# A predicated copy for the inverse's first level, and the next tile's rows ahead of the weights

**Profiler page.** One profiled execution on the slowest core, in us unless ns is written; L12 is line 12 of the kernel. 1 busy time (PEld: TensorE's weight loads), 2 busy tenths in 40 slices (PEclk: granted clock), 3 DMA queues, 4 the chain that ended last, 5 costly groups with the idle time before them and its releaser, 6 DMA issues. The chain is left out here.

```text
span 5692.0 us, 152497 instructions
## 1 busy us (share of the span) xinstructions
PE 4832.8 (85%) x50692; PEld 4188.1 (74%) x50692; DVE 3876.0 (68%) x10067; ACT 3659.1 (64%) x9026; POOL 1047.9 (18%) x975
## 2 busy tenths in 40 slices
PE   1999999899999999999999998999999765788882
PEld 0788788788887878888788787787877654676772
DVE  3788787787877878777787777887777522333335
ACT  2777777777777777777777777777777511444441
POOL 2122222222222222222222222211111013000004
PEclk6999999999999999999999999999999897898896
DMA  5222222222222222222222222221222132554443
GB/s 193 60 65 65 64 64 66 73 69 64 64 65 64 76 66 64 64 64 67 72 68 64 64 65 75 63 51 51 51 54 57 33 98 93 178 185 163 171 177 124
DMA packets 322339, 474.76 MB, mean 83 GB/s; under 512 B 85888, under 2 KB 267136, under 8 KB 302720
## 3 DMA queue, kind: packets, MB, share of 16 engines
q1 hardware_dynamic: 304784, 436.99, 26.2%
q0 software_dynamic: 6144, 16.79, 0.9%
q10 hardware_dynamic: 10608, 10.23, 0.5%
HBM read 351.96 MB, written 107.75 MB: 81 GB/s over the span
## 5 line engine op out<-in xcount | busy, mean ns | idle before, releaser
L1077 DVE SCALAR_TENSOR_TENSOR conv_acc<-bank,c_cur,conv_acc 128x256 f32<-128x256 f32 x2688 | 1284.3, 478 | 25.8 <-ACT conv_acc L894 5.7
L606 PE MATMUL bank<-x_cur,w_cur 128*128 128x259 f16 (+1 forms) x6144 | 896.2, 284 | 69.7 <-DMA g_cur<-g_parts 66.8
L951 ACT ACTIVATE inv<-bank 128x256 f16<-128x256 f32 x1536 | 605.7, 394 | 279.4 <-PE bank L701 257.9
L606 PEld LDWEIGHTS bank<-x_cur,w_cur 128*128 128x128 f16 (+1 forms) x6144 | 610.1, 105 | 154.4 <-DMA g_cur<-g_parts 67.7
L1133 DVE CAST_PREDICATED xs_lev<-mask,bank 128x256 f16<-128x256 uint16 x1536 | 658.2, 428 | 40.2 <-PE bank L690 3.8
L956 ACT ACTIVATE invt<-bank 128x256 f16<-128x256 f32 x1536 | 605.8, 394 | 13.9 <-PE bank L713 0.2
L749 PE MATMUL bank<-state,kq_t 128*128 128x128 f32 x2048 | 504.4, 330 | 121.2 <-issue 83.6
L1238 POOL TENSOR_TENSOR squares<-kq_t 128x1024 f32<-128x1024 f32 x128 | 242.4, 1894 | 1919.8 <-ACT kq_t L906 1919.8
L1146 DVE SCALAR_TENSOR_TENSOR state<-state,t_cur,bank 128x128 f32<-128x128 f32 x1024 | 352.7, 344 | 271.3 <-PE bank L771 266.9
L1140 DVE SCALAR_TENSOR_TENSOR rhs<-bank,t_cur,v_rows 128x128 f32<-128x128 f32 x1024 | 353.0, 345 | 268.6 <-issue 154.5
L894 ACT ACTIVATE conv_acc<-bank,c_cur 128x256 f32<-128x256 f32 x896 | 420.9, 470 | 173.8 <-PE bank L606 173.4
(11 more groups left out here) (242 smaller groups left out, 11455.1 us busy)
## 6 DMA issues: line engine op xcount, KB each, us to landing
w_cur<-w_parts_scratch SPq DMA_DIRECT2D x128, 1024.0 KB, 6.8
ew<-e_parts_scratch SPq DMA_DIRECT2D x117, 896.0 KB, 5.5
x_cur<-x_parts_scratch SPq DMA_DIRECT2D x128, 259.0 KB, 7.1
x_slots<-no_rows SPq DMA_DIRECT2D x128, 256.0 KB, 6.4
e_parts_scratch<-e_pair SPq DMA_DIRECT2D x96, 224.0 KB, 2.9
y_scratch<-y_buf SPq DMA_DIRECT2D x128, 128.0 KB, 2.3
y_in<-y_scratch SPq DMA_DIRECT2D x32, 512.0 KB
rows<-x_slots SPq DMA_DIRECT2D x39, 256.0 KB, 5.0
```

Of the source, the lines that this page charges most:

```text
L606: last = mm(bank[c % 2][:, 0:PW], w_cur[res][:, wp, k, c * P:(c + 1) * P].bitcast(BF16 if wp else F16), x_cur[res][:, xp, k, 0:PW].bitcast ...
L951: a(half(inv[g][:], l, 0), packed(halves(bank[4 + g]), l), ACT.Copy).then_inc(t_kept, 1)
L1077: v.scalar_tensor_tensor(acc, bank[c % 2][:, i:i + TB], c_cur[res][:, c, i:i + 1], acc, ALU.mult, ALU.add).then_inc(tap_step if i < TAPS - ...
```

**Old kernel.**

| what | value |
|---|---|
| the profiled execution's own time | 5693.82 us |
| its span | 5692.0 us |
| PE / DVE / ACT busy | 4832.8 / 3876.0 / 3659.1 us |
| granted TensorE clock, mean of the span | 0.919 |
| head loop, 2000 to 3000 us: PE busy / DVE busy / granted clock | 918.64 us / 786.17 us / 0.95 |
| expert tiles, 4900 to 5100 us: PE busy / granted clock / DMA share | 167.42 us / 0.94 / 0.51 |
| L1109, first op of level 0 (DVE), min / median / max | 410 / 826 / 1177 ns |
| L1112, second op of level 0 (DVE), min / median / max | 424 / 841 / 1262 ns |
| L956, `keep_tt` (ACT), 128x256, mean | 394 ns |
| rows of a tile, median from issue to landing | 5.0 us |

**Task.**

```python
def step(S, inp):                       # one token; nh = 3, h = 8 heads, d = 128
    qt, kt, vt, bt, gt = inp
    S = S * jnp.exp(gt)[..., None, None]
    for i in range(nh):
        ki, vi, bi = (kt[:, :, i], vt[:, :, i], bt[:, :, i])
        kS = jnp.einsum('bhd,bhde->bhe', ki, S)
        S = S + bi[..., None, None] * (ki[..., None] * (vi - kS)[:, :, None, :])
    o = jnp.einsum('bhd,bhde->bhe', qt, S)
    return (S, o)
...
def step(acc, p):                       # one of E = 8 experts; F = 816, D = 256
    uw, ub, gw, gb, dw, db, w = p
    h = jax.nn.silu((xf @ gw.T + gb) * (xf @ uw.T + ub))
    return (acc + w[:, None] * (h @ dw.T + db), None)
```

**Change tried.** The first level of the inverse is the identity plus the masked half of the system. Before, two DVE operations over 128x512 wrote it into `invt`. Now a second buffer `first` holds the identity from the start, and one `copy_predicated` writes the masked entries of its later half (128x256). As `first` isn't `invt`, level 1's `tt` product is taken over all 128 columns of a unit and its eviction writes all of `invt` (128x512). In the expert half the rows of tile j + 1 are issued ahead of the bias and the weights of tile j.

```diff
@@ -398,6 +398,7 @@
             inv = [sb(f"inv{g}", [P, 4, P], F16) for g in range(2)]
             invt = [sb(f"invt{g}", [P, 4, P], F16) for g in range(2)]
             xs = [sb(f"xs{g}", [P, 4, P], F16) for g in range(2)]
+            first = [sb(f"first{g}", [P, 4, P], F16) for g in range(2)]
             xs_lev = [[sb(f"xs_lev{g}_{l}", [P, 4, P], F16) for l in range(1, LEVELS)] for g in range(2)]
             mask4 = sb("mask4", [P, LEVELS - 1, 4, P], F16)
             sv = sb("sv", [P, UN], F32)
@@ -676,7 +677,7 @@
                         @skip(sb_)
                         def turn0(g):
                             pe.wait_ge(l0_made, 2 * nb + g + 1)
-                            turn_units(g, invt[g]).then_inc(l0_turned, 1)
+                            turn_units(g, first[g]).then_inc(l0_turned, 1)
 
                         @skip(sb_)
                         def level_x(l, g):
@@ -698,7 +699,7 @@
                             if l > 1:
                                 pe.wait_ge(tt_kept, nth(l - 1, g) + 1)
                             for u in range(4):
-                                last = mm(packed(bank[4 + g][:, u * HP:(u + 1) * HP], l), invt[g][:, u],
+                                last = mm(packed(bank[4 + g][:, u * HP:(u + 1) * HP], l), (invt if l > 1 else first)[g][:, u],
                                           half(xs_lev[g][l - 1][:, u], l, 0), start=True, stop=True)
                             last.then_inc(t_made, 1)
 
@@ -710,8 +711,11 @@
                                 pe.wait_ge(n_made, UN * nb + UN)
                             at_least(pe, tt_kept, nth(l, g))
                             for u in range(4):
-                                last = mm(packed(bank[3][:, u * HP:(u + 1) * HP], l), xs_lev[g][l - 1][:, u],
-                                          half(invt[g][:, u], l, 1), start=True, stop=True)
+                                if l == 1:
+                                    last = mm(bank[3][:, u * P:(u + 1) * P], xs_lev[g][0][:, u], first[g][:, u], start=True, stop=True)
+                                else:
+                                    last = mm(packed(bank[3][:, u * HP:(u + 1) * HP], l), xs_lev[g][l - 1][:, u],
+                                              half(invt[g][:, u], l, 1), start=True, stop=True)
                             last.then_inc(tt_made, 1)
 
                         @skip(sb_)
@@ -953,7 +957,10 @@
                         @skip(sb_)
                         def keep_tt(l, g):
                             act.wait_ge(tt_made, nth(l, g) + 1)
-                            a(half(invt[g][:], l, 1), packed(halves(bank[3]), l), ACT.Copy).then_inc(tt_kept, 1)
+                            if l == 1:
+                                a(invt[g][:].rearrange("p a b -> p (a b)"), bank[3][:], ACT.Copy).then_inc(tt_kept, 1)
+                            else:
+                                a(half(invt[g][:], l, 1), packed(halves(bank[3]), l), ACT.Copy).then_inc(tt_kept, 1)
 
                         @skip(sb_)
                         def keep_res(g):
@@ -1049,6 +1056,7 @@
                     for l in range(1, LEVELS):
                         v.tensor_copy(mask4[:, l - 1], mask_sb[:, l, None, :].broadcast_to([P, 4, P]))
                     for g in range(2):
+                        v.tensor_copy(first[g][:], rep16[:])
                         for l in range(1, LEVELS):
                             v.tensor_copy(xs_lev[g][l - 1][:], rep16[:])
                     for i in range(RING):
@@ -1106,10 +1114,10 @@
                         def level0(g):
 
                             dve.wait_ge(high_made, 2 * nb + g + 1)
-                            v.tensor_tensor(invt[g][:], n_high[g][:], mask_sb[:, 0, None, :].broadcast_to([P, 4, P]), ALU.mult)\
-                                .then_inc(l0_step, 1)
-                            dve.wait_ge(l0_step, 2 * nb + g + 1)
-                            v.tensor_tensor(invt[g][:], invt[g][:], rep16[:], ALU.add).then_inc(l0_made, 1)
+                            dve.sem_inc(x_waited, 1)
+                            v.copy_predicated(half(first[g][:], 0, 1),
+                                              half(mask_sb[:, 0, None, :].broadcast_to([P, 4, P]), 0, 1).bitcast(U16),
+                                              half(n_high[g][:], 0, 1)).then_inc(l0_made, 1)
 
                         @skip(sb_)
                         def keep_k(g):
@@ -1613,13 +1621,20 @@
     with nc.Block() as block:
         @block.sync
         def _(sp):
+            def load_rows(j):
+                row = sp.value_load(plan[0:1, 0, j:j + 1], min_val=0, max_val=E * B * T - TS)
+                if j >= 2:
+                    sp.wait_ge(x_turned, j - 1)
+                sp.dma_start(rows[j % 2][:], x_slots[bass.ds(row, TS), :].rearrange("(s p) d -> p s d", p=P))\
+                    .then_inc(x_in[j % 2], 16)
+
             for j in range(NSLOT):
                 i = j % 2
-                row = sp.value_load(plan[0:1, 0, j:j + 1], min_val=0, max_val=E * B * T - TS)
+                if j == 0:
+                    load_rows(0)
+                if j + 1 < NSLOT:
+                    load_rows(j + 1)
                 e = sp.value_load(plan[0:1, 1, j:j + 1], min_val=0, max_val=E - 1)
-                if j >= 2:
-                    sp.wait_ge(x_turned, j - 1)
-                sp.dma_start(rows[i][:], x_slots[bass.ds(row, TS), :].rearrange("(s p) d -> p s d", p=P)).then_inc(x_in[i], 16)
                 if j >= 2:
                     sp.wait_ge(prods, FT * (j - 1))
                 sp.dma_start(bias[i][:, 0], up_b[:, bass.ds(e * FT, FT)]).then_inc(b_in[i], 16)
```

**Predicted.** TensorE was taken to set the pace in both halves, standing idle once per round. From 5690 us, 135 us for the head loop and 150 us for the expert tiles were subtracted: 5405 us, 8 in 10 between 5330 and 5510 us.

**Effect.** New time over old: 0.9288, so faster.

The kernel takes 5280.88 us (median of four, 5269.61 to 5294.14) against 5684.57 us before (5666.03 to 5709.33 beside it): the ratio is 0.9288 with a 95% interval of 0.9242 to 0.9334, some 405 us less.

The account below looks back on a forecast made before the run.

Parts of the forecast that it names:

- Head loop, forecast 135 us: Head loop: TensorE's 1.3 us wait for the right side goes, 1.05 us net per body, times 128: 135 us.
- the wider product and eviction: Head loop: 512 more matmul columns per body and two 512-column evictions on ACT, deducted at 0.2 + 0.15 us per body.
- the right side stood behind the two operations of group 0: Head loop: DVE's two operations, 1.16 and 1.26 us, precede the right side, so TensorE waits 1.33 us after its projection.
- its bounds of 0.4 to 1.2 us: Head loop, first level: one predicated copy of half the elements should take 0.4 to 1.2 us.
- Tiles, forecast 150 us of 173: Expert tiles: rows issued a tile earlier are there in time, ending TensorE's waits; 150 of 173 us taken as gain.
- The floor of 533 us: Expert tiles: the 706 us stage would take 533 us without idle time and at full clock.
- The reserve of 23 us: Expert tiles: only 150 of 173 us taken, as some waits return for weights or ACT and end tiles gain nothing.
- The rival, less clock for denser work: Head loop: clock falls from 0.95 to about 0.87, matmul time grows about 360 us, end near 5760 us; slower 0.03.

**Why the prediction missed.**

**The direction held and both waits went; the size did not hold, and one reason was half right.** 5405 us was forecast, 5330 to 5510 as the range, and 5281 us was measured. The main cause of the measured 405 us: TensorE lost two recurring waits, in each of 128 bodies of the head loop 1.3 us for the right side that VectorE makes, and in each tile some 3 us for the tile's rows. With them went stretches at half clock (1.2 GHz) that had followed the first wait about every second time (43 falls of the clock behind 85 such waits in 3000 us), and the second at a price of 58 us over 38 waits. In the head loop TensorE is idle 150 us less and busy 67 us less, in the tiles 115 and 58 us.

**Head loop, forecast 135 us, measured 228 us** with level 0 alone changed and the loads as before (ratio 0.9598). This is the step that failed: the sum counted a wait of 1.3 us as 1.3 us and left the clock's share of the head loop at nothing. The idle time was sized rightly: 148.5 us over 127 bodies is 1.17 us each, and with 0.21 us of columns taken off 0.96 us, where 1.05 was said. Missing was the clock. TensorE's busy time fell by 74 us although the bodies have 27 us of columns more, so about 101 us came back from it, 0.8 us per body (two kernels with this loop unchanged lay 9 us below and 4 us above before); the granted clock rose from 0.95 to 0.98. That the idle time is its cause is shown by the kernel before with ten more, useless matmuls put into that wait: it became 72 us faster (ratio 0.9873), its clock 0.98, and its own matmuls took 83 us less.

The Trainium skill, "TensorE: Matmul & The Clock Gate", Part 1, says that the default state is throttled and that activity releases the throttle. The trace agrees in that direction, as additional matmuls in the head loop's wait and in the tiles' wait each raised the clock, and the windows wholly at one level read 0.50 or 1.00.

**That the wider product and eviction would take back 0.35 us per body, 45 us.** With them alone, and level 0 still made by its two operations, the kernel took 11 us more (3 less to 24 more). The new wait for the eviction is real, 0.28 us in each body, but other waits of the body shrink, and idle time rises by 15 us only. The term was too large by some 30 us.

**That the right side stood behind the two operations of group 0 and this cost the 1.3 us.** It names the wait rightly and its cause only half. With the right side simply moved ahead the kernel became 49 us slower (ratio 1.0087): TensorE then waited 1.31 and 0.40 us for level 0 at its turns, 144.4 us in 3000 us where it had waited 112.7 for the right side. The four operations of level 0 and the right side between them are one piece of VectorE's work that TensorE needs at nearly one moment. The gain came because that piece shrank: in the median of 128 bodies it lasted 3.77 us before and 2.45 us after. The forecast had the copy within its bounds of 0.4 to 1.2 us, 1.12 us in the mean, but it argued from half the elements, and that it came out is in part luck: every copy ended 0.28 or 0.29 us after the GpSimd operation beside it, and so had both of group 0's operations before. Before, the right side and both operations of group 1 still had to run when GpSimd's second subtraction was over; now the right side and the second copy run beside that subtraction.

**Tiles, forecast 150 us of 173, measured 172 us** with the loads alone moved (ratio 0.9696). The floor of 533 us, the stretch with no idle time and at full clock, was reached: 533.7 us. The reserve of 23 us for waits for weights or for ScalarE was not needed; the DMA share rose to 0.67 and TensorE was idle 5.5 us in all. Here the forecast did count the clock, by the 0.91 of the window, and this floor came out right. With 24 useless matmuls in each tile's wait and the old order of loads the kernel was 40 us faster, at a clock of 0.99: this share of the gain is the clock's too.

**The rival, less clock for denser work.** It looked at the right quantity with the wrong sign. TensorE was busy 95% of the head loop instead of 92%, all but 1% of the tiles, and the clock rose in both. The forecast had the numbers to see it: the loop's clock stood at 0.95, its long busy stretches at 1.00, so the missing 0.05 had to lie in or behind its waits.

**The range.** Its low end of 5330 us was 49 us too high. Of the 120 us by which the gain (405 us) passed the forecast gain (285 us), the head loop has 93 (228 - 135) and the tiles 22 (172 - 150); without the clock's 101 us the head loop would have stayed within what was said.

**What to carry to other kernels.**

- Where TensorE sets the pace and the granted clock of a stretch is below 1.00, price a recurring wait at its length plus the busy time that a higher clock would give back: busy time times the clock of the stretch is the floor. Here the wait of 1.17 us net was worth 0.8 us more. The floor need not be reached: in the head loop 5% of 3956 us is 198 us, and 101 us came back, as the dips at the loop's turns stayed.
- The row that names a wait names the last result to arrive. Before taking its place in the order for the cause, look at the next instructions of the waiting engine: if they need what stood ahead of that result, only less work helps.
- A cheap test of the clock's share is to fill the wait with useless matmuls. If the kernel gets faster with more work, the clock was part of the wait's price.
- Before pricing a VectorE operation by its elements, look at where it ends. If it ends at a fixed distance behind a GpSimd operation, as here 0.28 us, its length is mostly that one's remainder, and fewer operations beside GpSimd help more than smaller ones.

**What the runs showed that I had not expected.**

- A kernel with 1270 matmuls more was 72 us faster, one with 888 more 40 us faster. The wait of 1.3 us in the head loop was followed by a dip about every second time (43 dips behind 85 waits); in the tiles the clock still read 1.00 during the 2.91 us wait and fell after it, while TensorE was working again.
- The predicated copy of 128x256 fp16 within SBUF took 1122 ns in the mean and 726 ns at least, while the predicated copies of the same shape that read 32-bit values from PSUM took 428 ns in the mean of 1536. The copy's length follows GpSimd's work. In before, GpSimd and VectorE around one body's level 0:

```profile
2497.55 2.45 POOL L1245 TENSOR_TENSOR n_low<-n_t,n_high 128x512 bf16<-128x512 f32 x2 [1.33 <-ACT n_high L940]
...
2499.02 1.26 DVE L1112 TENSOR_TENSOR invt<-invt,rep 128x512 f16<-128x512 f16 x1
2499.96 0.90 POOL L1252 TENSOR_TENSOR y_buf<-o_norm,gate 128x256 f32<-128x256 f32 x1
...
2500.46 0.68 DVE L1109 TENSOR_TENSOR invt<-n_high,mask_sb 128x512 f16<-128x512 f16 x1
...
2501.17 0.42 DVE L1112 TENSOR_TENSOR invt<-invt,rep 128x512 f16<-128x512 f16 x1
```

  The addition that begins at 2499.02 ends at 2500.28, 0.28 us after the subtractions; the multiplication that begins at 2500.46 ends at 2501.14, 0.28 us after GpSimd's operation of 2499.96; the last addition has no GpSimd work beside it and takes 0.42 us. So it is in the whole trace: the operations of level 0 that begin while GpSimd works end 0.28 or 0.29 us after its operation, whatever their own length, and the others take 0.41 to 0.43 us. Each of the 256 copies of after began beside GpSimd's work, the shortest too, so no run shows what the copy takes alone. The Trainium skill, "GPSIMD Engine Reference", Specifications, says that GpSimd's SBUF interfaces are shared with VectorE and contended for by VectorE's instructions with two SBUF inputs. The trace agrees: the two operations and the copy read two operands in SBUF, and all are late by what is left of GpSimd's work.
